# State products of the two heads issued in turn, output matrices' product on both array halves, convolutions and half steps moved in TensorE's order

## The edit

In `y_of` the six products of a unit are ordered by product and then by head, so that consecutive products write different halves of the PSUM partitions. The two weight matrices of each direction are loaded to that direction's half of the partitions by two transfers of half the size, their two products run on different rows of the array and write two banks, and ScalarE copies them out earlier (after the first unit's activations). The first convolution of unit 2 is split off and put before `scores_of(1)`, its second one before the squares of unit 0; `proj_c(3)` goes before `experts_input(0)`; half step 4 goes between the output products of units 2 and 3, `experts_input(1)` behind half step 9, `logits_of(1)` behind half step 10; ScalarE's and VectorE's lists follow by one half step.

```diff
--- before.py
+++ after.py
@@ -161,7 +161,7 @@
         wp = cut(D, 6, P)
         SK = L + KCONV - 1
         stack = [[cut(SK) for d in range(D)] for s in range(S)]
-        mo_sb = cut(4, P)
+        mo_sb = cut(2, P)
         at_late = used[0]
         used[0] = at_early
         a_t = [cut(TB) for _ in range(NA)]
@@ -201,7 +201,7 @@
         dtT_ps, decT_ps = bank[6][:, 0:L], bank[6][:, L:2 * L]
         dt_ps = bank[1][:, 0:L].rearrange("p (j n) -> p j n", j=JT)
         few_ps = bank[3][:, 0:2]
-        mo_ps = bank[1][:, L:L + D * C].rearrange("p (d c) -> p d c", d=D)
+        mo_ps = (bank[0][:, L:L + C], bank[5][:, 0:C])
         spread_ps = (bank[7], bank[6])
         x3_ps, logit_ps, rw_ps, x2_ps = (bank[2][:, L:2 * L], bank[5][:, 0:L]), bank[2], bank[2], bank[2]
 
@@ -439,7 +439,8 @@
             act.dma_start(few[0:1, :], rows_d[0:1, ROW_DTB:ROW_OPB]).then_inc(few_in, 16)
             act.dma_start(wc[:, 0, 4 * P:6 * P], wc_d[:, 0, 4 * P:6 * P]).then_inc(tap0_in, 16)
             act.dma_start(wc[:, 1, 0:4 * P], wc_d[:, 1, 0:4 * P]).then_inc(inw_in[1], 16)
-            act.dma_start(mo_sb[0:HALF, :, :], mo_d).then_inc(mo_in, 16)
+            for d in range(D):
+                act.dma_start(mo_sb[d * HALF:d * HALF + HALF, :, :], mo_d[:, 2 * d:2 * d + 2, :]).then_inc(mo_in, 16)
 
             def residual(s):
 
@@ -501,6 +502,9 @@
 
             silus_xb(0)
             silus_cz(0)
+            act.wait_ge(mo_ready, 1)
+            for d in range(D):
+                act.activation(mo_w[:, d, :], mo_ps[d], ACT.Copy, scale=cols[:, GN[d]:GN[d] + 1]).then_inc(mo_copied, 1)
             high_parts(1)
             silus_xb(1)
             high_parts(2)
@@ -510,10 +514,6 @@
             act.activation(c1, factor[:, 0, :], ACT.Identity, bias=ones[:, 0:1]).then_inc(base_coef, 1)
             act.activation(c2, shift, ACT.Copy, scale=-1.0).then_inc(base_coef, 1)
             residual(0)
-            act.wait_ge(mo_ready, 1)
-            act.wait_ge(dtall_ready, 1)
-            for d in range(D):
-                act.activation(mo_w[:, d, :], mo_ps[:, d, :], ACT.Copy, scale=cols[:, GN[d]:GN[d] + 1]).then_inc(mo_copied, 1)
             act.wait_ge(gwt_in, 16)
             act.activation(gw_hi[:, :], gwt, ACT.Copy).then_inc(gw_ready, 1)
             squares(0)
@@ -561,10 +561,10 @@
                     squares(3)
                 if i < 7:
                     high_parts(1)
-                if i == 8:
+                if i == 9:
                     keep_x2(1)
                     experts_high(1)
-                if i == 9:
+                if i == 10:
                     score_sigmoid()
 
             for e in STEPS:
@@ -873,8 +873,9 @@
             norm(1)
             half_hidden(7)
             half_hidden(8)
+            half_hidden(9)
             experts_low(1)
-            half_hiddens(9, SPLIT)
+            half_hiddens(10, SPLIT)
 
             def hidden_low(q):
                 dve.wait_ge(hhi_ready, q + 1)
@@ -966,8 +967,6 @@
                 return pe.matmul(o, wp[:, d, 2 * g + 1, :], st[:, far:far + L], start=False, stop=True)
 
             def proj_xb(u):
-                if u == U - 1:
-                    pe.wait_ge(mo_copied, D)
                 conv(u, 0, xb_ps[u][:, 0:L])
                 conv(u, 1, xb_ps[u][:, L:2 * L]).then_inc(xb_ready, 1)
 
@@ -1022,15 +1021,22 @@
                 d = u % D
                 pe.wait_ge(m_ready, u + 1)
                 pe.wait_ge(xdt_ready, u + 1)
+                src, one, both = (0, 0, P) if d == 0 else (1, P, 0)
+                first = slice(0, L) if d == 0 else slice(P, LB)
+                last = slice(L, LB) if d == 0 else slice(0, P)
+
+                def head(h):
+                    return y_ps[u][HD * h:HD * h + HD, :], lmask[u][:, h, :]
+
                 for h in range(NHD):
-                    o = y_ps[u][HD * h:HD * h + HD, :]
-                    m = lmask[u][:, h, :]
-                    src, one, both = (0, 0, P) if d == 0 else (1, P, 0)
-                    m0 = m[:, 0:L] if d == 0 else m[:, P:LB]
-                    m1 = m[:, L:LB] if d == 0 else m[:, 0:P]
-                    pe.matmul(o[:, one:one + P], xdt[u][:, src, h, :], m0[:, one:one + P], start=True, stop=True)
-                    pe.matmul(o[:, both:both + P], xdt[u][:, src, h, :], m0[:, both:both + P], start=True, stop=False)
-                    ins = pe.matmul(o[:, both:both + P], xdt[u][:, 1 - src, h, :], m1, start=False, stop=True)
+                    o, m = head(h)
+                    pe.matmul(o[:, one:one + P], xdt[u][:, src, h, :], m[:, first][:, one:one + P], start=True, stop=True)
+                for h in range(NHD):
+                    o, m = head(h)
+                    pe.matmul(o[:, both:both + P], xdt[u][:, src, h, :], m[:, first][:, both:both + P], start=True, stop=False)
+                for h in range(NHD):
+                    o, m = head(h)
+                    ins = pe.matmul(o[:, both:both + P], xdt[u][:, 1 - src, h, :], m[:, last], start=False, stop=True)
                 ins.then_inc(y_ready, 1)
 
             def squares_of(u):
@@ -1062,9 +1068,10 @@
             time_steps(1)
             proj_xb(0)
             gates(0)
-            pe.wait_ge(mo_in, 16)
+            pe.wait_ge(mo_in, D * 16)
             for d in range(D):
-                ins = pe.matmul(mo_ps[:, d, :], mo_sb[0:HALF, 2 * d, :], mo_sb[0:HALF, 2 * d + 1, :], start=True, stop=True)
+                part = here[d][0]
+                ins = pe.matmul(mo_ps[d], mo_sb[part, 0, :], mo_sb[part, 1, :], start=True, stop=True)
             ins.then_inc(mo_ready, 1)
             spread(0)
             spread(1)
@@ -1073,19 +1080,20 @@
             proj_xb(1)
             tokens_of(0)
             scores_of(0)
+            pe.wait_ge(mo_copied, D)
             proj_c(1)
             tokens_of(1)
+            conv(2, 0, xb_ps[2][:, 0:L])
             scores_of(1)
             y_of(0)
             y_of(1)
             spread(2)
             spread(3)
-            conv(2, 0, xb_ps[2][:, 0:L])
+            conv(2, 1, xb_ps[2][:, L:2 * L]).then_inc(xb_ready, 1)
             squares_of(0)
             out_of(0)
             squares_of(1)
             out_of(1)
-            conv(2, 1, xb_ps[2][:, L:2 * L]).then_inc(xb_ready, 1)
             gates(1)
             proj_c(2)
             proj_xb(3)
@@ -1140,8 +1148,8 @@
                     half_step(i)
 
             pe.wait_ge(msq_ready, D)
+            proj_c(3)
             experts_input(0)
-            proj_c(3)
             tokens_of(2)
             scores_of(2)
             tokens_of(3)
@@ -1155,13 +1163,14 @@
             half_steps(2, 4)
             squares_of(2)
             out_of(2)
+            half_step(4)
             squares_of(3)
             out_of(3)
-            half_steps(4, 9)
+            half_steps(5, 10)
             experts_input(1)
-            half_step(9)
+            half_step(10)
             logits_of(1)
-            half_steps(10, SPLIT)
+            half_step(11)
 
             for e in STEPS:
                 f = e - SPLIT
```

## The computation

```python
def _mamba2(u, in_w, conv_w, ...):               # u: [b, l, 64], one direction
    zxbcdt = u @ in_w.T
    z, xBC, dt = ...                             # split
    xBC = silu(conv_b + sum(xp[:, k:k + l, :] * conv_w[:, k] for k in range(4)))
    x, Bm, Cm = ...                              # split: 128, 128, 128
    dt = softplus(dt + dt_bias); A = -exp(A_log)
    # 2 heads of 64, state 128: h = exp(dt*A) * h + dt*x (outer) B;  y_t = h . C_t
    y = y + xh * D[None, None, :, None]
    y = y.reshape(b, l, D_INNER) * silu(z)
    y = rmsnorm(y, gnorm_w)
    return y @ outp_w.T

def attn(x, ...):
    xn = rmsnorm(x, norm_w)
    out_f = _mamba2(xn[..., :64], f_...)
    out_b = flip(_mamba2(flip(xn[..., 64:], 1), b_...), 1)
    return x + concatenate([out_f, out_b], -1) @ op_w.T + op_b

def ffn(x, ...):                                 # 64 experts of 88, top 8 in 4 of 8 groups
    rw = route(x, gate_w, gate_bias)             # sigmoid scores, grouped top-k, scaled
    routed = einsum('eth,te->th', mlp of every expert (silu(x Wg') * (x Wu')) Wd', rw)
    return routed + mlp(x, Sg, Su, Sd)           # shared width 176

x = x + attn(layernorm(x), ...)                  # x: 16 x 256 x 128, f32
x = x + ffn(layernorm(x), ...)
```

## Where the time went without the edit

| | before |
|---|---|
| time, median of 3 | 144.62 us (144.51 to 144.63) |
| the profiled execution's own time | 144.6 us |
| its span (slowest of 8 cores) | 142.9 us (141.8 to 142.9) |
| granted TensorE clock | 1.00 |
| PE / PEld busy | 135.1 us (95%) / 111.3 us (78%) |
| DVE busy | 118.4 us (83%) |
| ACT / POOL busy | 96.7 us (68%) / 96.3 us (67%) |
| chain that ended last | PE 68%, DVE 14%, issue 6%, ACT 5%, POOL 4% |

### Its profile

One profiled execution on the slowest core, in us unless ns is written; L12 is line 12 of the kernel. 1 busy time (PEld: TensorE's weight loads), 2 busy tenths in 40 slices (PEclk: granted clock), 3 DMA queues, 4 the chain that ended last, 5 costly groups with the idle time before them and its releaser, 6 DMA issues.

```text
span 142.9 us, 2587 instructions; the slowest of 8 cores (141.8 to 142.9 us)
## 1 busy us (share of the span) xinstructions
PE 135.1 (95%) x719; PEld 111.3 (78%) x719; DVE 118.4 (83%) x275; ACT 96.7 (68%) x201; POOL 96.3 (67%) x139
## 2 busy tenths in 40 slices
PE   5989989999999899999999999999999999999991
PEld 4656868889889799868877888888888888888850
DVE  2582878778759539987999999999999999999962
ACT  0458785369367885577988887777877698766530
POOL 4479173844876980067669999879878978785340
PEclk9999999999999999999999999999999999999999
DMA  5788704300653350004403333343133000000002
GB/s 87 212 203 175 275 3 119 112 0 0 159 167 91 99 146 7 0 0 121 101 0 110 115 112 114 107 108 87 41 101 110 0 0 0 0 7 0 2 2 73
DMA packets 5393, 11.32 MB, mean 79 GB/s; under 512 B 834, under 2 KB 1858, under 8 KB 5378
## 3 DMA queue, kind: packets, MB, share of 16 engines
q1 hardware_dynamic: 4592, 10.36, 26.9%
q10 hardware_dynamic: 786, 0.79, 1.9%
HBM read 10.89 MB, written 0.26 MB: 78 GB/s over the span
## 4 chain that ended last, share of the span: by engine, by line
PE 68%; DVE 14%; issue 6%; ACT 5%; POOL 4%; POOLq 1%; DVEq 0%; ACTq 0%
PE bank L955 16%; PE bank L957 15%; PE bank L956 15%; PE bank L919 4%; PE bank L965 3%; PE bank L966 3%; DVE arena L737 3%; POOL arena L416 2%; DVE arena L904 2%; PE bank L1031 1%; DVE arena L842 1%; PE bank L1054 1%; POOL h_lo L426 1%; PE bank L997 1%; PE bank L1033 1%
## 5 line engine op out<-in xcount | busy, mean ns | idle before, releaser
L364 POOL TENSOR_TENSOR w_lo<-w_stage,w_hi 128x384 fp32r<-128x384 f32 x46 | 47.4, 1042 | 25.5 <-ACT w_hi L454 24.5
L955 PE MATMUL bank<-x_hi,w_hi 128*128 128x512 f32 (+1 forms) x116 | 41.1, 355 | 0.4 <-DVE arena L737 0.3
L956 PE MATMUL bank<-x_hi,w_lo 128*128 128x512 f32 (+1 forms) x116 | 40.0, 345 | 0.0
L957 PE MATMUL bank<-x_lo,w_hi 128*128 128x512 f32 (+1 forms) x116 | 40.0, 345 | 0.0
L587 ACT ACTIVATE h_hi<-arena 128x512 fp32r<-128x512 f32 x46 | 28.6, 632 | 14.2 <-DVE arena L904 11.5
L426 POOL TENSOR_TENSOR h_lo<-arena,h_hi 128x208 fp32r<-128x208 f32 x46 | 31.6, 699 | 7.3 <-ACT h_hi L587 7.0
L904 DVE TENSOR_TENSOR arena<-arena,bank 128x512 f32<-128x512 f32 x44 | 28.7, 674 | 0.0
L883 DVE TENSOR_TENSOR h_lo<-arena,h_hi 128x304 fp32r<-128x304 f32 x46 | 28.2, 637 | 0.3 <-ACT h_hi L587 0.3
L955 PEld LDWEIGHTS bank<-x_hi,w_hi 128*128 128x128 f32 x116 | 21.9, 189 | 4.1 <-issue 1.3
L842 DVE TENSOR_TENSOR arena<-bank,arena 128x512 f32<-128x512 f32 x34 | 23.0, 677 | 1.4 <-PE bank L957 1.4
L957 PEld LDWEIGHTS bank<-x_lo,w_hi 128*128 128x128 f32 x116 | 21.9, 189 | 2.7
(11 more groups left out here) (151 smaller groups left out, 171.2 us busy)
## 6 DMA issues: line engine op xcount, KB each, us to landing
w_stage<-in_wall SPq DMA_DIRECT2D x23, 384.0 KB, 3.5
arena<-in_wc SPq DMA_DIRECT2D x2, 256.0 KB, 5.7
arena<-in_wc SPq DMA_DIRECT2D x1, 384.0 KB, 7.9
arena<-in_wc ACTq DMA_DIRECT2D x1, 256.0 KB, 6.4
arena<-in_x SPq DMA_DIRECT2D x1, 128.0 KB, 2.4
arena<-in_x ACTq DMA_DIRECT2D x1, 128.0 KB, 3.2
arena<-in_wc ACTq DMA_DIRECT2D x1, 128.0 KB, 5.2
arena<-in_mo ACTq DMA_DIRECT2D x1, 128.0 KB, 9.2
```

What stands on the lines that cost most here:

```text
L364: pool.tensor_tensor(w_lo[:, at], staged(i), w_hi[:, at].bitcast(F32), ALU.subtract).then_inc(wlo_ready, 1)
L955: pe.matmul(o, wk[0], hi, start=first, stop=False)
L956: pe.matmul(o, wk[1], hi, start=False, stop=False)
L957: return pe.matmul(o, wk[0], lo, start=False, stop=final)
```

## On the chip

Run time went down by 0.91%.

| | before | after |
|---|---|---|
| time, median | 144.62 us (144.51 to 144.74, 4 runs) | 143.33 us (143.13 to 143.44, 4 runs) |
| ratio | | 0.9909, 95% interval 0.9892 to 0.9926 |
| span of the slowest core | 142.9 us | 141.6 us |
| PE / DVE busy | 135.1 / 118.4 us | 133.7 / 118.4 us |

The kernel is 1.29 us faster. VectorE's lines are the same up to L875.

A forecast was written before the change was run, and what follows sets the result against it. The prediction took TensorE to bound the kernel. Its terms, 0.9 + 0.6 - 0.4 = 1.1 us, turned 144.6 into 143.5 us, range 142.8 to 144.4 us.

The forecast's parts named there:

- State products: In a unit's state products, alternating the heads saves about 0.3 us; three units count, unit 0 buys nothing: 0.9 us.
- Convolution: Before the scores, the moved half, some 0.8 us of work, fills TensorE's 0.6 us wait for ScalarE: net gain 0.6 us.
- Half steps: One fills the 0.3 us wait before the second squares but delays norm, logits and routing: about 0.4 us given back.
- Whatever start the expert stage gains reaches the end: Expert stage: any earlier start should reach the kernel's end, unless VectorE, busy 73.64 of 75.00 us, is the real limit.
- TensorE bounds the kernel: Whole kernel: TensorE hardly stops from 14.60 us and is busy for all 75.00 us of the expert stage.
- Output matrices' product: It ends where TensorE waits for the decay anyway, and its copies fall into a wait of ScalarE: 0.
- The strongest counter case: Later norm and sigmoid push routing back, VectorE holds the expert stage, lead lost plus 0.4 us: 145.0 us; slower, chance 0.08.

## Review

### Why the prediction was right, and where a step of it was not

The forecast was 143.5 us, made of three terms: 0.9 us for the state products, 0.6 us for the convolution, 0.4 us given back by the half steps (a half step is one chunk of the expert stage for one sequence alone). Measured were 143.33 us, 1.29 us less than before. That the sum came so near is in part luck: the two gains were put too high, by 0.2 and 0.1 us of time even with the move that the convolution needed, and the price of the half steps was put too high by nearly 0.4 us. The main cause is that TensorE comes out of the mixer earlier: 0.67 us through the state products of the two heads issued in turn (run alone: 143.93 against 144.60 us), and 0.48 us through the convolution moved together with `proj_c(3)` (144.12 against 144.60 us). With both and the output matrices' product, but the half steps as before, the kernel took 143.29 us (the kernel before, measured beside it, 144.57 us), which is the whole gain. The chain of waits behind the last output product, 18.8 us of norm, sigmoid and routing, kept its length (18.85 us before, 18.83 us after) and began earlier.

- **State products, forecast 0.9 us: the mechanism right, the size a little high.** A unit (one direction of one sequence) fell from 1.09 us to 0.81 us (0.88 in unit 1), because products that write different halves of the output partitions run side by side, and now all twelve records do. That unit 0 would bring nothing, since unit 1 waits for VectorE's mask, was right too. The other three units save 0.8 us in the trace (0.23 us in unit 1, 0.27 and 0.29 us in the two of sequence 1), 0.67 us in the time. The Trainium skill, page "TensorEngine Tiling (Array Packing)", section "Key Properties", says that different tiles can execute weight loads and products in parallel. The trace agrees: 0.055 us a record in turn, 0.11 us alone. The trace also shows that the order of issue decides it: the second head's products had to be near the first head's in TensorE's list.
- **Convolution, forecast 0.6 us: the step that failed.** The prediction took the wait of 0.6 us before the scores, once filled with a convolution, as gained. Moved alone, the convolution gained nothing (144.72 against 144.60 us): TensorE arrived earlier at the transposes of the experts' input and waited 0.79 us there for VectorE's norm, which nothing had made earlier. Only `proj_c(3)`, put ahead of those transposes, filled that gap, and the two moves together brought 0.48 us in the time and 0.66 us in the trace; the prediction did not count on that move. Its sum survived because both moves were in the change.
- **Half steps, forecast 0.4 us given back: the late start right, the price too high.** The half step between the output products of sequence 1's two units lets the second squares start 0.44 us later in the chain of waits. But it takes away a wait of 0.29 us, and the squares then count 0.34 us in place of 0.58 us, so they end, and the norm behind them starts, only 0.20 us later. With the half steps put back the kernel took 143.29 us in place of 143.33 us, which is no difference that can be measured.
- **"Whatever start the expert stage gains reaches the end": right.** The second full expert step, behind TensorE's last wait for VectorE, came 1.29 us sooner after the first decay spread, and the time fell by 1.29 us. The exact match is chance: with parts of the change alone the time fell by 0.1 to 0.2 us less than this interval.
- **"TensorE bounds the kernel": only in part.** From the last output product at 41 us to the second full expert step at 60 us the end is set by norm, sigmoid, pair sums and routing on the other engines. With 2.9 us of TensorE's half step work left out, the way to this step kept its length on a core with full clock (45.76 against 45.74 us from the first decay spread); the kernel as a whole took 145.21 us, since the granted clock fell on six of the eight cores. With GpSimd's addition of the gate bias left out, and nothing of TensorE's work, it lost 0.55 us (45.19 us), and the time came to 142.86 us, with runs from 142.66 to 143.53 us. A lead that TensorE wins before 41 us passes, because this chain begins with its output product; a lead won inside it does not.
- **Output matrices' product, forecast 0: consistent, not isolated.** Its saved time shows up in the wait before the decay spread, 0.55 us after against 0.33 us before. The trace intervals of state products (0.80 us) and convolution with `proj_c(3)` (0.66 us) add up to 1.46 us, and all changes but the half steps gave 1.49 us, which leaves 0.03 us to it behind the first decay spread; in the times the parts make 1.15 of 1.28 us, and the 0.13 us between them have no run that explains them. It had no run of its own.

The strongest counter case, routing pushed back until VectorE holds the expert stage, did not come: counted from the first decay spread, the sigmoid's table load began 1.26 us earlier than before (32.57 against 33.83 us), though it stands one half step later in ScalarE's list.

### What to carry to other kernels

A wait that is filled is gained only if the next meeting point with another engine also comes earlier, or has work to fill it; follow the freed time to that point before counting it. An engine that is over 90% busy need not set the end: follow the chain, and see whether it holds any of the engine's work. Products that use half the output columns of the array should alternate between the halves in the issue order, one by one.

### What the runs showed of the hardware

- f32 products of 128x64 weights and 128 columns count 0.055 us a record when they alternate between the halves of the output partitions, and 0.11 us when they run on one half.
- A pause of TensorE can cost more than the work that was taken away. With the third product left out of sequence 1's half steps, all eight cores had the same wait of 1.97 us for VectorE. Around it (TensorE 0.29 us busy from 56.0 to 58.2 us) the clock of core 4 fell, and the core was granted 0.50 of the clock from 58.2 to 64 us, the lower level of 1.2 GHz in place of 2.4, and a product of 512 columns counted 0.43 us in place of 0.23. That core took 143.5 us; core 5, with the same wait and the whole clock, 140.8 us. From the first decay spread on it is 129.0 against 126.8 us: 2.2 us for the clock, the rest of the difference is a later start. Six of the eight cores showed a lowered mean clock (0.974 to 0.988), two did not; why these two kept it, the run does not show. The windows of the two cores (length, then busy us of PE, PEld, DVE, ACT, POOL, then PEclk), core 4 first:

```profile
56.00:58.20 2.20, 0.29 (x3) 0.08 (x1) 2.20 (x16) 0.77 (x2) 0.00 (x0) 0.87 0.00 0
58.20:61.00 2.80, 2.74 (x7) 2.22 (x8) 2.77 (x10) 2.24 (x6) 0.60 (x1) 0.50 0.00 0
```

```profile
58.20:61.00 2.80, 2.50 (x12) 1.75 (x11) 2.77 (x10) 2.28 (x6) 1.02 (x1) 1.00 0.00 0
```

- The four small records of the squares (one column each) count 0.58 us in the chain of waits when TensorE had waited for VectorE, and 0.34 us when it came to them running, where they overlap the product before: a wait of 0.29 us cost another 0.24 us.
